# Attention scores in 64-row halves of the array, double-buffered operands, and token mixing moved behind the barrier

**Profile.** How to read it: one execution, slowest core, us unless ns; L and a number is a source line. 1 busy time by engine, 2 the same in 40 slices (tenths; PEclk the granted TensorE clock), 3 DMA queues, 4 the chain that set the end, 5 groups by cost and what they waited for, 6 DMA issues and landing times. The chain is left out here.

```text
span 779.2 us, 12412 instructions
## 1 busy us (share of the span) xinstructions
PE 606.5 (78%) x4106; PEld 485.4 (62%) x4106; DVE 414.9 (53%) x1016; ACT 292.1 (37%) x691; POOL 279.1 (36%) x253
## 2 busy tenths in 40 slices
PE   3698779999406479699979988899596878999960
PEld 3587679899304356467556746665375767899950
DVE  6428934544285566455745535470473594444426
ACT  3254125555201034334433434256143521555530
POOL 3265667777309100100010000000033765777760
PEclk9989899999857689899989998999878988999995
DMA  8224123353436905450625170500012411333338
GB/s 240 69 83 117 41 68 103 106 173 102 153 122 221 154 2 182 63 82 17 190 37 82 47 189 10 83 1 3 14 51 82 138 29 28 106 105 103 102 98 314
DMA packets 50597, 76.18 MB, mean 98 GB/s; under 512 B 6528, under 2 KB 28896, under 8 KB 50528
## 3 DMA queue, kind: packets, MB, share of 16 engines
q1 hardware_dynamic: 42352, 54.74, 26.8%
q0 software_dynamic: 7808, 20.61, 8.7%
q10 hardware_dynamic: 384, 0.13, 0.1%
HBM read 46.23 MB, written 29.10 MB: 97 GB/s over the span
## 5 line engine op out<-in xcount | busy, mean ns | idle before, releaser
L1533 DVE TENSOR_REDUCE peak<-psum 128x1 f32<-128x128 f32 (+3 forms) x256 | 112.5, 485 | 88.5 <-PE psum L1351 84.2
L1348 PE MATMUL psum<-kx,qx 127*128 127x256 f32 (+2 forms) x256 | 90.1, 411 | 16.0 <-DMA qx<-extended_qk 14.8
L1270 ACT ACTIVATE probs<-psum 128x896 f32<-128x896 f32 x64 | 58.7, 917 | 53.1 <-PE psum L1375 53.0
L451 POOL TENSOR_TENSOR b_wglo<-raw,b_wghi 128x704 fp32r<-128x704 f32 x1 | 1.7, 1684 | 173.9 <-ACT b_wghi L519 173.9
L1372 PE MATMUL psum<-qx,kx 128*128 128x512 f32 (+1 forms) x128 | 45.4, 438 | 22.5 <-DMA qx<-neg_peak 18.9
L1348 PEld LDWEIGHTS psum<-kx,qx 127*128 127x128 f32 x256 | 47.3, 206 | 18.8 <-issue 15.0
L1233 POOL TENSOR_TENSOR x<-x,bo 128x1024 f32<-128x1024 f32 (+1 forms) x4 | 9.4, 2344 | 133.3 <-DVE xt L163 133.2
L114 PE MATMUL psum<-a_eguhi,a_xnlo 128*128 x156 | 48.5, 352 | 3.2 <-issue 1.7
L114 PE MATMUL psum<-b_eguhi,b_xnlo 128*128 x156 | 47.8, 348 | 3.2 <-DVE b_xnlo L931 1.5
L1351 PE MATMUL psum<-mask_b,ident_b 128*128 128x128 bf16 x256 | 50.0, 237 | 0.0
L1401 PE MATMUL psum<-probs,vx 128*32 128x128 f32 (+3 forms) x512 | 39.9, 462 | 1.7 <-DVE peak L1533 1.7
(11 more groups left out here) (352 smaller groups left out, 1848.6 us busy)
## 6 DMA issues: line engine op xcount, KB each, us to landing
extended_qk<-qkhi SPq DMA_DIRECT2D x32, 256.0 KB, 2.3
kx<-extended_qk SPq DMA_DIRECT2D x16, 384.0 KB, 9.0
qx<-extended_qk SPq DMA_DIRECT2D x16, 384.0 KB, 10.9
extended_qk<-qklo SPq DMA_DIRECT2D x16, 256.0 KB, 2.0
raw<-in_wg SPq DMA_DIRECT2D x16, 176.0 KB, 2.4
raw<-in_wu SPq DMA_DIRECT2D x16, 176.0 KB, 2.5
raw<-in_wd SPq DMA_DIRECT2D x16, 176.0 KB
x<-in_x SPq DMA_DIRECT2D x4, 512.0 KB, 6.8
```

What stands on the lines that cost most here:

```text
L1270: nc.scalar.activation(pr[:, off[0]:off[2]], psum[:, BANK_EARLY[s % 2]:BANK_EARLY[s % 2] + 2, :] .rearrange("p a c -> p (a c)")[:, 0:off[2 ...
L1348: pe.matmul(psum[:, bank, col:col + keys], qx[u][0:PEAK_ROW, t * UH + j, i * P:(i + 1) * P], kx[u][0:PEAK_ROW, j, 0:keys], start=col == 0, ...
L1533: last = nc.vector.reduce_max(peak[:, at:at + 1], psum[:, ring[m % len(ring)], col:col + (i + 1) * P], AX_X)
```

**Starting point.**

| what | value |
|---|---|
| median time | 786.74 us |
| the profiled execution, its time | 781.05 us |
| its span | 779.2 us |
| mean granted clock of TensorE | 0.896 |
| PE busy | 606.5 us (78%) |
| VectorE (DVE) busy | 414.9 us (53%) |
| ScalarE (ACT) busy | 292.1 us (37%) |
| GpSimd (POOL) busy | 279.1 us (36%) |

**Task.**

```python
x = x + 0.5 * ffn(layernorm(x))
x = x + attn(layernorm(x))
x = x + 0.5 * ffn(layernorm(x))
...
qkv = x @ Wqkv.T + b_qkv
scores = einsum('bqhd,bkhd->bhqk', q, k) * scale + alibi_bias
scores = where(causal, scores, -1e9)
p = softmax(scores, axis=-1)
ctx = einsum('bhqk,bkhd->bqhd', p, v).reshape(B, S, D)
return ctx @ Wout.T + b_out
...
# ffn: sigmoid router, the best 2 of 8 experts for each token, and a shared expert
picked = all_out[topk_idx, arange(T)[:, None]]
routed_out = (topk_w[..., None] * picked).sum(axis=1)
```

**Patch.**

- The extended operands of a head take 64 rows of the array (the row for the maximum is now row 63 of a half), without the zeros of the other head: a head's score matmuls contract over 63 or 64 rows, in the upper or the lower half by the head's parity. A mask is added by two 64-row matmuls.
- While one head's exponential scores are computed, the maximum scores of another head, in the other half, are issued alternately with them (`both_early`, `both_late`). The pieces of a head's maximum scores come in reverse order of size.
- `kx` and `qx` have a set for even and one for odd batches; their loads for a batch no longer wait for the batch before to have used them.
- The loop over the batches is written out.
- The reads of `mixed` and the mixing of the first feed-forward are done in the attention's block: chunk 0 before the first projections, chunk 1 before the second normalisation, chunks 2 and 3 after the first set's maxima. The landing place is `probs`.
- The masks come as 8 DMAs of GpSimd at the start. The maxima are placed by two DMAs in place of one.

```diff
-PEAK_ROW = P - 1
+PEAK_ROW = P // 2 - 1
...
-        mask_b = keep("mask_b", [P, 2, P], BF16)
-        ident_b = keep("ident_b", [P, P], BF16)
+        mask_b = keep("mask_b", [P, 2, 2, P], BF16)
+        ident_b = keep("ident_b", [P, 2, P], BF16)
...
+                if first:
+                    sp.wait_ge(masks_loaded, 8 * 16)
                 for i in range(PUTS):
-                    sp.wait_ge(put_back[i], 16 * len(range(i, NB, PUTS)))
-                for c in range(NCH):
-                    sp.dma_start(landing_of(c).rearrange("p (a b) -> p a b", b=2 * D),
-                                 mixed[c * 2 * S:(c + 1) * 2 * S, :].rearrange("(i p w) d -> p i (w d)", p=P, w=2))\
-                        .then_inc(mixed_loaded[c], 16)
+                    sp.wait_ge(put_back[i], signalled(i, PUTS) + 16 * len(range(i, NB, PUTS)))
                 if not first:
+                    for c in range(NCH):
+                        sp.dma_start(landing_of(c).rearrange("p (a b) -> p a b", b=2 * D),
...
                     nc.gpsimd.tensor_scalar(tri_b[:, 0, :], apart[:, :], 0.0, None, ALU.is_gt).then_inc(made, 1)
+                if first:
+                    for t in range(2):
+                        for h in range(2):
+                            own, source = slice(t * P // 2, (t + 1) * P // 2), slice(h * P // 2, (h + 1) * P // 2)
+                            pool.dma_start(ident_b[own, h, :], ident_in[source, :]).then_inc(masks_loaded, 16)
+                            pool.dma_start(mask_b[own, h, :, :], maskq_in[source, :, :]).then_inc(masks_loaded, 16)
...
-        kx = [sb(f"kx{u}", [P, UH, S], F32R) for u in range(2)]
-        qx = [sb(f"qx{u}", [P, 2 * UH, S], F32R) for u in range(2)]
+        kx = [[sb(f"kx{v}{u}", [P, UH, S], F32R) for u in range(2)] for v in range(2)]
+        qx = [[sb(f"qx{v}{u}", [P, UH, S], F32R) for u in range(2)] for v in range(2)]
...
-        PIECES = (((0, 0), (1, 256)), ((2, 0),), ((3, 0),))
...
+        PIECES = (((3, 0),), ((2, 0),), ((0, 0), (1, 256)))
...
-        def bodies(eng, body):
-
-            with eng.Fori(0, B - 2) as b:
-                body(b, 2)
-            body(B - 2, 1)
-            body(B - 1, 0)
+        def bodies(body):
+
+            for b in range(B):
+                body(b, min(B - 1 - b, 2))
...
+                for c in range(NCH):
+                    if c == 1:
+                        sp.wait_ge(landed[0], 16)
+                    sp.dma_start(landing_of(c), mixed[c * 2 * S:(c + 1) * 2 * S, :]
+                                 .rearrange("(i p w) d -> p i (w d)", p=P, w=2)).then_inc(landed[c], 16)
                 sp.dma_start(bv[:, :], bv_in.partition_broadcast(P)).then_inc(small_loaded, 16)
...
-                def extend(u):
+                def extend(b, u):
+                    if b < 2:
+                        sp.wait_ge(aug_loaded[b][u], 6 * 16)
+                    else:
...
                         rows = slice((P // 2) * t, (P // 2) * t + ALIBI_ROW)
-                        for dst, n in ((kx[u][rows], 2 + t), (qx[u][rows, t * UH:(t + 1) * UH], t)):
+                        for dst, n in ((kx[b % 2][u][rows], 2 + t), (qx[b % 2][u][rows], t)):
                             sp.dma_start(dst.bitcast(F32), extended_qk[n, feats].rearrange("(h d) g c -> (d g) h c", d=HD))\
                                 .then_inc(extended[u], 16)
...
-                        sp.wait_ge(late_scores, b * H + U2)
-                        extend(0)
-                        sp.wait_ge(late_scores, b * H + H)
-                        extend(1)
-
-                bodies(sp, body)
...
-                    pool.memset(kx[u][:, :, :].bitcast(F32), 0.0).then_inc(zeroed, 1)
-                    pool.memset(qx[u][:, :, :].bitcast(F32), 0.0).then_inc(zeroed, 1)
-                    pool.wait_ge(zeroed, 2 * u + 2)
-                    own = slice(u * UH, (u + 1) * UH)
-                    pool.dma_start(kx[u][PEAK_ROW:, :, :], aug_in[0][2:3, own, :]).then_inc(aug_loaded[u], 16)
...
-                    for t in range(2):
-                        rows = slice((P // 2) * t + ALIBI_ROW, (P // 2) * t + ALIBI_ROW + 2)
-                        pool.dma_start(kx[u][rows, :, :], aug_in[t][0:2, own, :]).then_inc(aug_loaded[u], 16)
-                        pool.dma_start(qx[u][rows, t * UH:(t + 1) * UH, :], aug_in[t][2:4, own, :]).then_inc(aug_loaded[u], 16)
+                for v in range(2):
+                    for u in range(2):
+                        pool.memset(kx[v][u][:, :, :].bitcast(F32), 0.0).then_inc(zeroed, 1)
+                        pool.memset(qx[v][u][:, :, :].bitcast(F32), 0.0).then_inc(zeroed, 1)
+                        pool.wait_ge(zeroed, 4 * v + 2 * u + 2)
+                        own = slice(u * UH, (u + 1) * UH)
+                        loaded = aug_loaded[v][u]
...
+                            pool.dma_start(kx[v][u][rows, :, :], aug_in[t][0:2, own, :]).then_inc(loaded, 16)
...
-                    act.dma_start(qx[u][PEAK_ROW:, :, :].bitcast(F32).rearrange("p h (i c) -> p (h i) c", c=P),
-                                 neg_peak[:, :].bitcast(F32)).then_inc(peak_placed, 16)
+                    for t in range(2):
+                        peak_row = slice((P // 2) * t + PEAK_ROW, (P // 2) * t + PEAK_ROW + 1)
+                        act.dma_start(qx[(n - 1) // 2 % 2][u][peak_row, :, :].bitcast(F32).rearrange("p h (i c) -> p (h i) c", c=P),
+                                      neg_peak[t * UH * TT:(t + 1) * UH * TT, :].bitcast(F32)).then_inc(peak_placed, 16)
 
...
-                        for i, col in piece:
-                            keys = max(256, (i + 1) * P)
-                            pe.matmul(psum[:, bank, col:col + keys], qx[u][0:PEAK_ROW, t * UH + j, i * P:(i + 1) * P],
-                                      kx[u][0:PEAK_ROW, j, 0:keys], start=col == 0, stop=False, skip_group_check=True)
-                        for i, col in piece:
-                            last = pe.matmul(psum[:, bank, col + i * P:col + (i + 1) * P], ident_b[:, :], mask_b[:, 0, :],
-                                             start=False, stop=True, skip_group_check=True)
-                        last.then_inc(piece_done, 1)
+                    rows = slice((P // 2) * t, (P // 2) * t + PEAK_ROW)
+                    keys = max(256, (i + 1) * P)
+                    pe.matmul(psum[:, bank, col:col + keys], qx[q // 2 % 2][u][rows, j, i * P:(i + 1) * P],
+                              kx[q // 2 % 2][u][rows, j, 0:keys],
+                              start=col == 0, stop=False, skip_group_check=True)
...
+                def max_diagonal(k, bank, i, col):
+
+                    return k % 2, psum[:, bank, col + i * P:col + (i + 1) * P], 0
+
+                def add_masks(*places):
+
+                    last = {}
+                    for h in range(2):
+                        for t, out, which in places:
+                            last[t] = pe.matmul(out, ident_b[half_of(t), h, :], mask_b[half_of(t), h, which, :], start=False,
+                                                stop=h == 1, skip_group_check=True)
+                    return last
+
+                def max_scores(u, q, k, n):
+
+                    bank = wait_ring(u, q, len(PIECES) * k + n)
+                    for i, col in PIECES[n]:
+                        max_score(u, q, k, bank, i, col)
+                    for i, col in PIECES[n]:
+                        last = add_masks(max_diagonal(k, bank, i, col))
+                    last[k % 2].then_inc(piece_done, 1)
...
+                def exp_score(b, s, i):
 
                     u, k = s // U2, s % U2
                     t, j, _ = head(u, k)
-                    return lambda i: kx[u][:, j, i * P:(i + 1) * P], lambda i: qx[u][:, t * UH + j, i * P:S]
-
-                def scores_early(b, s):
-
-                    keys, queries = operands(s)
-                    bank = BANK_EARLY[s % 2]
+                    rows = half_of(t)
+                    keys, queries = kx[b % 2][u][rows, j, i * P:(i + 1) * P], qx[b % 2][u][rows, j, :]
...
+                def both_early(b, s, u, q, k):
+
+                    for n in range(2):
+                        i = TT - 1 - n
+                        bank = wait_ring(u, q, len(PIECES) * k + n)
+                        if n == 0:
+                            wait_early(b, s)
+                        max_score(u, q, k, bank, i, 0)
+                        exp_score(b, s, n)
+                        last = add_masks(max_diagonal(k, bank, i, 0), exp_diagonal(s, n))
+                        last[k % 2].then_inc(piece_done, 1)
+                    last[s % 2].then_inc(early_scores, 1)
+
+                def both_late(b, s, u, q, k):
+
+                    n = 2
+                    bank = wait_ring(u, q, len(PIECES) * k + n)
+                    wait_late(b, s)
+                    for m, (i, col) in enumerate(PIECES[n]):
+                        max_score(u, q, k, bank, i, col)
+                        exp_score(b, s, 2 + m)
```

(109 more changed lines are left out.)

119 lines of the change are left out of this document (58 added, 61 removed).

**Effect.** Slower: a run takes 1.6% more time than it did.

The kernel after takes 796.58 us, the median of 4 runs (791.11 to 799.29), against 786.91 us before: the ratio is 1.016 (95% interval 1.011 to 1.021), so it is slower, by 9.7 us between the medians. Ten further runs of it, beside 19 of the kernel before, gave 793.57 against 786.7 us, 1.010 (1.005 to 1.015), 6.9 us between the medians.

A forecast was written before the change was run, and what follows sets the result against it. The attention was taken as bound by TensorE where the change acts, with VectorE's floor next. Scores -24, barrier -10, placed maxima +7 and the masks' DMAs +1 made -26 us, so 761 us, 744 to 781 in 8 of 10 cases.

The forecast's parts named there:

- The assumption that two halves run side by side: Attention scores: two heads' matmuls in the two 64-row halves overlap; rows showed it only for narrow outputs.
- 24 us from the scores: Attention: 11 us from heads with a projection, 10 us behind waits, and 0.15 us for each other head.
- VectorE's floor is 1.94 us a head: Plain heads: 4 maxima of 485 ns bound a head once paired, so it gains only about 0.15 us.
- A head with a projection is left with 2.7 to 3.0 us: Attention: down from 3.83 us, a gain of about 0.9, four times a batch in three batches: 11 us.
- Pairing should take about 1.5 us from each stretch behind a wait: Heads at half the granted clock, more than 3.2 us each: 7 such stretches, 10 us in all.
- 9.6 us from the barrier: Before the attention's first transposes: mixing of three chunks, 8 operations each at about 0.4 us, leaves the path.
- 7 us for the placed maxima: The 18.9 us in 4 waits grows by 7 us, as eight operand loads instead of four go out just ahead.
- The route to the other side: Row halves do not overlap: doubled mask matmuls add 35 us to a bound PE, about 815 us; slower: 0.08.

**Why the prediction was wrong.**

I had forecast 761 us (744 to 781) from 786.7 us, and the kernel took 796.6 us (793.6 in ten further runs). The main cause of the loss is the granted clock: matmuls that use half the array's height, above all those without a partner, left TensorE at 1.2 GHz in three places although it had work all the time. With only the lone ones put back to full height the ratio to the time before was 0.997 (0.992 to 1.002), where the unchanged kernel beside it had 1.010 (1.005 to 1.015); the medians of all ten runs are 789.5 and 793.6 us, so that the whole kernel gained 4 to 10 us. By the profiles it was 10.0 us: 2.9 us in the first set's maxima and 7.1 us in the last batch, where the clock had been 0.50 with TensorE busy 4.00 of 4 us. With every height put back, the first paired stretch took 31.8 us instead of 34.4 to 36.4; there the number of mask matmuls was halved too. From the last expert matmuls to the second feed-forward the kernel before took 359.4 us, the changed one 364.9 and 366.4, and with the lone matmuls at full height 357.0.

The Trainium skill, in TensorE: Matmul & The Clock Gate, Part 1: The HAM clock gate, says that the clock is held at half by default and that activity releases it. This trace agrees in that the clock stood at 0.50 behind the waits, but here a TensorE that the profile shows busy stayed at 0.50 for 12 us, and in the last batch fell to it while at work; the measurement decides.

**The assumption that two halves run side by side** was right: the two matmuls of a pair start within 0.04 us of each other.

**24 us from the scores** was wrong, in three terms.
- "VectorE's floor is 1.94 us a head": too high. Back-to-back maxima take 0.40 us each, less than the mean record of 485 ns, because the records of neighbours overlap; a plain head takes 1.59 us instead of 2.09, a gain of 0.50 and not 0.15 us. The stretches of plain heads gained 2.0, 3.6 and 2.7 us. With all heights put back, and so without overlap, they still gained 3.3 us of these 8.4, so some 5 us are what the halves gave.
- "A head with a projection is left with 2.7 to 3.0 us": it took 3.66 us, against 3.83 before, so that 11 us came down to 2. PE itself works 3.25 us of it: the pairs take more than half of the serial time, in part because the halving saves nothing on the masks, each of which is now two matmuls. The other 0.42 us it waits for a bank, as there are only two for this set, and a third piece needs the first one's maximum to be taken.
- "Pairing should take about 1.5 us from each stretch behind a wait": the step that failed. I took the length of the low clock, some 4 us, as given and made the work in it shorter. It became longer, 12 to 17 us in the first stretch behind the first maxima instead of 4.2, and it lasted through all of the first set's maxima; and a new one appeared in the last batch. Both of these I had counted as untouched. The runs give 2.9 us for the first set's maxima, 7.1 us for the last batch and 4.5 us for the first paired stretch, 14.5 us that turned a gain into a loss. Behind the later waits the pairs were at 1.00 after 6 to 7 us, the kernel before after 5 to 6.

**9.6 us from the barrier** was wrong as a place and too large as a size. The mixing of chunks 1 to 3 left the path, but it had been hiding GpSimd's drain (its sequencer's last step in the block, 8.3 us to 212.7 us), so that the reads start 5.5 us later; and GpSimd's memsets, which had run under TensorE's projections, now run beside VectorE's normalising, 5.5 us for operations of 1.4 us. The transposes start no earlier. With GpSimd's memsets held back until the normalised tokens stood, the transposes came 5.3 us earlier, and the following stretch took 4.7 us more. With the mixing alone put ahead of the barrier again the kernel took 799.6 us, 6 us more by the medians but with overlapping intervals; the profiles have 3.5 us for the two stretches concerned. So the move is worth some 3.5 us, most likely because GpSimd's set-up is then over before the operand loads start; that this is the reason is not shown. The forecast had put this set-up at nothing, though the second operand set lengthened it from 18 to 30 us. With the mixing at its old place the stretch to the end of the first maxima took 53.5 us instead of 46.5 before; without the 2.9 us of the clock, some 4 us are left for the second set.

**7 us for the placed maxima** was wrong: the wait grew from 18.9 to 19.8 us. **The route to the other side** that I named, halves that do not overlap, was not the one that came; its terms also add up to 819 us and not 815.

What stays open: the second feed-forward took 220.4 us in the first profile, with the same code, and in three more executions with the change 217.4, 217.7 and 220.7 us, against 215.9 us in the one profile before; so a part at least is spread. The first one ended its expert matmuls at 203.6 to 207.8 us, against 203.9 us. And the kernel with all heights back is 0.7% slower than before, though its attention is 1.8 us shorter.

**What to carry to other kernels.**

Packing two small matmuls into halves of the array pays only while they are really paired: let those that stay alone use the full height, and look at the granted clock of each stretch, not at TensorE's busy share. Before moving work behind a barrier, look at what it had been covering on the other engines: here a drain of 8 us, and memsets and DMA issues of GpSimd that the change had itself lengthened from 18 to 30 us. And if an engine has reached its floor, take the floor from operations that stand back to back, not from a mean duration.

**What the runs showed of the hardware.**

- The granted clock stood at 0.50 for 12 to 17 us of paired half-height matmuls with PE busy 3.8 to 4.0 of each 4 us, in five profiles; with all heights full it was at 1.00 after 3 us. Lone half-height matmuls brought it from 1.00 to 0.50 in the last batch, with PE busy 3.5 to 4.0 of 4 us. Later paired stretches were at 1.00 after 6 to 7 us and kept it; the reason for the difference is not shown. In a kernel that alternated heights the clock stood at 0.50 with PE busy 4.00 of 4 us.
- A change between 64 and 128 rows from one matmul to the next costs about 0.2 us at 2.4 GHz (0.31 us from start to start for 256 columns, instead of 0.12 us with no change); at 1.2 GHz they start 0.51 us apart. A kernel that alternated them was 40% slower, at a mean clock of 0.727.
- VectorE's `tensor_scalar` operations on SBUF stood still beside GpSimd's memsets: one of 0.40 us took 4.5 us, and a 128x4 one 1.6 us instead of 0.17. Not every one-input operation did: the statistics of four tiles took 1.40 us with a memset beside them and 1.41 without. The mixing operations, with two SBUF inputs, were not slowed either: four took 1.66 us with a memset beside them and 1.67 without. The Trainium skill, in the GPSIMD Engine Reference, Key points, names contention with operations in a 2-port mode and with those that have two SBUF inputs. No trace tells the mode of the slowed operations; for two inputs none showed beside a memset, which reads no SBUF, and no run sets them beside GpSimd work that does.
- GpSimd's drain at the end of a block with indirect DMAs took 7.6 to 8.3 us.
